# A conv, attention and expert kernel: every engine's steps of a turn in a newly searched order

## The diff under test

The slots of most steps are changed, and with them the order on each engine. No step is added or taken away, and `SPAN` stays. In the diff, cut to its core, the numbers of a line are the slots of the step's repeats; the steps left out on TensorE, ScalarE, VectorE and GpSimd are changed in the same manner.

```diff
     ("clear", tuple((k,) for k in range(OPENED)), 0, dict(
-        sp=(0, 0, 17.24, 118.4, 121.84, 122.26, 122.68, 126.97, 127.07, 130.43, 131.23, 131.54, 131.8,))),
+        sp=(0, 13.076, 17.389, 22.191, 126.99, 130.43, 130.543, 132.132, 134.131, 134.682, 135.756, 140.146,
+            140.459,))),
     ("tx", GROUPS_OF_ROWS, 0, dict(
-        pe=(1.99, 6.42, 9.46, 9.62, 10.24, 10.34, 14.89, 23.93, 25.28, 25.61, 28.13, 31.41, 32.09, 33.21,),
+        pe=(1.99, 6.194, 6.528, 9.221, 11.105, 11.701, 13.375, 23.876, 24.172, 24.764, 31.41, 31.75, 32.09,
+            33.21,),
...
     ("raw_free", ((0, 0), (0, 1), (1, 0), (1, 1)), 0, dict(
-        sp=(15.52, 15.8, 15.93, 46.62,))),
+        sp=(6.683, 9.88, 133.722, 137.951,))),
...
     ("cv", CONV_BATCHES, 0, dict(
-        pe=(57.29, 62.98, 82.72, 94.73, 103.22, 107.54, 129.95, 137.06,),
-        act=(64.53, 68.79, 87.6, 105.73, 108.1, 112.45, 142.5, 150.85,))),
+        pe=(60.709, 62.98, 82.72, 94.73, 103.22, 106.118, 130.727, 139.259,),
+        act=(64.53, 68.79, 85.175, 103.825, 110.159, 114.176, 144.875, 150.85,))),
     ("tok", ((),), 0, dict(
-        sp=(140.16,))),
+        sp=(148.985,))),
...
-    ("route_d", ((),), 2, dict(
-        dve=(0.41,))),
+    ("route_d", ((),), 1, dict(
+        dve=(156.454,))),
...
     ("b_ld", dict(
-        sp=(0.02, 5.06, 16.07, 18.26, 26.5, 45.55, 48.57, 114.22, 117.66, 121.94, 133.67, 156.57,))),
+        sp=(0.02, 0.831, 34.445, 46.698, 71.205, 98.303, 107.589, 122.53, 127.02, 128.725, 140.772, 155.52,))),
...
     ("b_sc", dict(
-        pool=(4.99, 15.46, 30.68, 44.83, 68.16, 79.67, 97.51, 115.38, 122.58, 129.79, 154.86, 159.11,))),
+        pool=(5.359, 15.829, 43.049, 45.247, 68.529, 80.039, 97.879, 108.879, 109.183, 109.412, 109.488,
+            159.083,))),
```

More of the change, by code:

```diff
@@ L97 @@
     ("clear", tuple((k,) for k in range(OPENED)), 0, dict(
-        sp=(0, 0, 17.24, 118.4, 121.84, 122.26, 122.68, 126.97, 127.07, 130.43, 131.23, 131.54, 131.8,))),
+        sp=(0, 13.076, 17.389, 22.191, 126.99, 130.43, 130.543, 132.132, 134.131, 134.682, 135.756, 140.146,
+            140.459,))),
     ("tx", GROUPS_OF_ROWS, 0, dict(
-        pe=(1.99, 6.42, 9.46, 9.62, 10.24, 10.34, 14.89, 23.93, 25.28, 25.61, 28.13, 31.41, 32.09, 33.21,),
-        act=(11.16, 11.28, 11.41, 12.17, 12.42, 13.82, 15.49, 27.34, 30.95, 32.05, 32.54, 34.07, 34.22, 35.54,))),
+        pe=(1.99, 6.194, 6.528, 9.221, 11.105, 11.701, 13.375, 23.876, 24.172, 24.764, 31.41, 31.75, 32.09,
+            33.21,),
@@ L102 @@
+        act=(10.859, 10.939, 11.098, 11.689, 13.295, 14.995, 15.965, 31.276, 31.534, 32.09, 32.485, 32.952,
+            34.22, 35.54,))),
     ("raw_free", ((0, 0), (0, 1), (1, 0), (1, 1)), 0, dict(
-        sp=(15.52, 15.8, 15.93, 46.62,))),
+        sp=(6.683, 9.88, 133.722, 137.951,))),
     ("stats", tuple((i, k) for i in range(2) for k in range(4)), 0, dict(
-        dve=(17.52, 25.99, 29.83, 34.98, 38.52, 42.94, 45.01, 46.91,))),
+        dve=(17.52, 25.99, 29.83, 34.98, 37.925, 42.94, 45.01, 46.91,))),
@@ L106 @@
     ("gs", ((),), 0, dict(
-        pe=(48.03,),
-        act=(3.75,),
-        dve=(49.74,))),
+        pe=(47.153,),
+        act=(10.78,),
+        dve=(49.65,))),
     ("gs_end", ((),), 0, dict(
-        dve=(49.82,))),
+        dve=(51.701,))),
     ("norm", tuple((r,) for r in range(4)), 0, dict(
-        act=(55.26, 61.23, 78.96, 96.55,))),
+        act=(55.654, 61.624, 79.354, 96.944,))),
     ("cv", CONV_BATCHES, 0, dict(
-        pe=(57.29, 62.98, 82.72, 94.73, 103.22, 107.54, 129.95, 137.06,),
@@ L116 @@
-        act=(64.53, 68.79, 87.6, 105.73, 108.1, 112.45, 142.5, 150.85,))),
+        pe=(60.709, 62.98, 82.72, 94.73, 103.22, 106.118, 130.727, 139.259,),
+        act=(64.53, 68.79, 85.175, 103.825, 110.159, 114.176, 144.875, 150.85,))),
     ("tok", ((),), 0, dict(
-        sp=(140.16,))),
+        sp=(148.985,))),
     ("yt", BATCHES, 0, dict(
-        pe=(151.55, 155.26, 156.93, 167.76, 171.89, 173.73, 178.35,),
-        dve=(164.35, 165.43, 168.95, 169.94, 175.83, 177.45, 180.76,))),
+        pe=(152.969, 155.26, 156.93, 166.921, 173.361, 175.201, 178.35,),
@@ L122 @@
+        dve=(166.074, 166.197, 167.402, 169.94, 175.83, 177.45, 179.738,))),
     ("ln_m", tuple((0, b) for b in range(NB)), 1, dict(
-        dve=(8.47, 9, 13.66, 14.2, 16.35, 21.81, 22.05,))),
+        dve=(8.741, 9.286, 9.816, 13.66, 16.856, 22.176, 22.697,))),
     ("ln_x", tuple((0, b) for b in range(NB)), 1, dict(
-        dve=(9.92, 12.05, 14.74, 19.13, 20.74, 22.89, 23.43,))),
+        dve=(9.92, 12.05, 14.74, 19.13, 19.581, 22.89, 23.43,))),
     ("ln_sq", tuple((0, b) for b in range(NB)), 1, dict(
-        act=(11.55, 14.87, 16.48, 20.33, 22.6, 24.63, 26.72,))),
+        act=(12.298, 14.87, 16.48, 20.33, 22.6, 25.934, 27.12,))),
@@ L128 @@
     ("ln_v", tuple((0, b) for b in range(NB)), 1, dict(
-        dve=(13.12, 15.81, 19.66, 21.28, 23.96, 25.36, 29.19,))),
+        dve=(13.12, 15.81, 18.562, 19.66, 23.96, 25.36, 29.19,))),
     ("ln_r", ((0,),), 1, dict(
-        dve=(30.35,))),
+        dve=(30.186,))),
     ("ln_c", tuple((0, b) for b in range(NB)), 1, dict(
-        dve=(33.26, 33.8, 34.34, 35.36, 41.4, 47.6, 48.64,))),
+        dve=(33.26, 33.935, 34.475, 35.495, 41.535, 47.446, 47.6,))),
     ("k", BATCHES, 1, dict(
-        pe=(34.68, 39.04, 39.54, 43.61, 46.18, 49.44, 50.94,),
+        pe=(34.68, 38.059, 40.005, 43.61, 46.18, 49.44, 50.94,),
@@ L136 @@
         dve=(37.85, 40.49, 41.93, 45.9, 48.5, 53.33, 54.75,))),
     ("qv", HALVES, 1, dict(
-        pe=(33.9, 35.29, 37.22, 40.33, 41.38, 42.83, 44.23, 45.29, 46.79, 48.67, 50.83, 52.11, 53.2, 53.58,),
-        act=(35.11, 36.78, 37.85, 38.92, 40.53, 42.71, 44.23, 44.97, 45.72, 46.08, 46.43, 51.09, 56.21, 57.23,),
-        dve=(35.89, 40.12, 41.03, 42.47, 44.54, 45.54, 46.44, 48.14, 49.66, 52.96, 55.77, 59.05, 60.78, 62.52,))),
+        pe=(33.9, 35.29, 37.22, 40.33, 41.38, 42.83, 44.23, 45.29, 46.91, 48.79, 50.95, 53.32, 53.7, 53.815,),
@@ L141 @@
+        act=(39.045, 39.643, 39.941, 42.71, 43.005, 43.053, 44.662, 46.271, 52.24, 53.378, 54.516, 56.33, 57.35,
+            57.635,),
+        dve=(35.89, 40.12, 41.03, 43.74, 44.54, 45.54, 46.44, 48.14, 49.78, 53.08, 55.89, 59.17, 60.9, 62.64,))),
     ("qs", BATCHES, 1, dict(
-        dve=(54.4, 56.14, 57.68, 59.41, 61.15, 62.89, 64.39,))),
+        dve=(54.4, 56.14, 57.68, 59.41, 61.15, 62.89, 63.456,))),
     ("kmax", ((),), 1, dict(
-        dve=(57.55,))),
+        dve=(54.937,))),
     ("exp", ((0,), (1,)), 1, dict(
-        act=(57.92, 65.89,))),
+        act=(57.458, 66.23,))),
@@ L147 @@
     ("kt", BATCHES, 1, dict(
-        pe=(61.83, 62.65, 67.09, 69.7, 71.48, 73.26, 73.71,),
-        act=(63.65, 64.19, 70.02, 72.13, 72.31, 75.26, 75.84,))),
+        pe=(61.83, 62.65, 67.09, 69.389, 71.169, 72.949, 73.71,),
+        act=(63.65, 64.19, 70.02, 72.13, 72.31, 75.84, 76.216,))),
     ("ksum", ((),), 1, dict(
-        dve=(66.61,))),
+        dve=(64.643,))),
     ("cx", BATCHES, 1, dict(
-        pe=(67.91, 68.8, 70.59, 71.93, 74.16, 76.22, 77.29,),
-        dve=(69.13, 70.59, 72.08, 72.46, 77.35, 77.74, 78.12,))),
+        pe=(67.91, 68.8, 70.59, 71.93, 74.16, 77.29, 77.616,),
@@ L155 @@
+        dve=(68.6, 70.59, 72.08, 72.46, 77.35, 77.74, 78.12,))),
     ("qn", BATCHES, 1, dict(
-        dve=(69.33, 70.82, 73.7, 77.61, 79.93, 81.24, 85.13,),
-        pool=(68.8, 69.44, 70.57, 71.71, 77.46, 83.8, 86.49,))),
+        dve=(66.512, 70.82, 73.7, 77.61, 79.93, 81.585, 85.13,),
+        pool=(70.184, 71.839, 71.924, 75.805, 76.517, 79.163, 84.672,))),
     ("m", ((),), 1, dict(
         pe=(79.2,),
-        dve=(79.07,))),
+        dve=(79.688,))),
     ("qb", BATCHES, 1, dict(
-        pe=(75.05, 78.19, 79.4, 81.19, 88.99, 90.79, 91.97,),
@@ L163 @@
-        act=(76.41, 79.87, 82.18, 82.44, 91.39, 92.87, 93.98,))),
+        pe=(75.05, 77.689, 79.709, 81.499, 89.299, 91.469, 92.224,),
+        act=(76.592, 79.369, 81.679, 81.744, 90.889, 93.494, 97.916,))),
     ("out", BATCHES, 1, dict(
-        pe=(80.29, 80.8, 88.62, 90.3, 91.47, 93.43, 101.42,),
-        dve=(82.44, 82.98, 91.39, 91.66, 92.57, 98.17, 103.01,))),
+        pe=(80.29, 80.8, 88.62, 90.277, 91.447, 93.7, 95.159,),
+        dve=(82.44, 82.98, 88.665, 91.93, 92.84, 98.44, 103.28,))),
@@ L169 @@
     ("ln_x", tuple((1, b) for b in range(NB)), 1, dict(
-        dve=(83.87, 85.67, 93.11, 95.26, 99, 100.07, 105.64,))),
+        dve=(83.87, 85.67, 93.11, 94.713, 99, 99.742, 106.238,))),
     ("ln_sq", tuple((1, b) for b in range(NB)), 1, dict(
-        act=(82.31, 93.46, 94.85, 98.59, 103.77, 106.85, 107.42,))),
+        act=(82.31, 88.045, 99.186, 100.828, 102.471, 104.047, 104.175,))),
     ("ln_v", tuple((1, b) for b in range(NB)), 1, dict(
@@ L175 @@
     ("ln_r", ((1,),), 1, dict(
-        dve=(109.6,))),
+        dve=(108.971,))),
     ("ln_c", tuple((1, b) for b in range(NB)), 1, dict(
-        dve=(111.21, 111.74, 112.28, 115.26, 115.8, 116.82, 119.74,))),
```

(63 more changed lines are left out.)

## The program it belongs to

```python
x = x + relu(conv3x3(group_norm(x), binary_kernel))           # 64 -> 64 channels
t = tokens(x)                                                 # 32 x 3136 x 64
t = t + attn(layer_norm(t))       # 8 heads of 8; keys softmax over 3136 positions,
                                  # queries softmax over the 8 channels of a head;
                                  # context = K V^T, att = context^T Q, out = Wr att + br
t = t + ffn(layer_norm(t))        # gate to 8 experts, top 2, softmax of the two;
                                  # each expert 64 -> 256 (gelu) -> 64, weighted sum
```

## The kernel as it stood

| | before |
|---|---|
| time, median of 3 runs | 3026.66 us |
| the profiled execution: its time | 3030.93 us |
| the profiled execution: its span | 3029.2 us |
| PE (TensorE) busy | 2621.2 us, 87% |
| DVE (VectorE) busy | 2241.7 us, 74% |
| ACT (ScalarE) busy | 1870.6 us, 62% |
| POOL (GpSimd) busy | 1798.8 us, 59% |
| DMA traffic | 358.84 MB, mean 118 GB/s |

### Its profile

The page is one execution under the profiler, slowest core; times in us unless marked ns, Lnnn a source line. Parts: engine busy times, 40 slices in busy tenths (PEclk is TensorE's granted clock), DMA queues, the critical chain, the costliest instruction groups (busy, mean ns, idle before and its releaser), DMA issues.

```text
span 3029.2 us, 59798 instructions
## 1 busy us (share of the span) xinstructions
PE 2621.2 (87%) x19582; PEld 1461.8 (48%) x19582; DVE 2241.7 (74%) x5086; ACT 1870.6 (62%) x3378; POOL 1798.8 (59%) x1781
## 2 busy tenths in 40 slices
PE   3786786889999999999999999999999977659996
PEld 2454454545454545454555544454545443226664
DVE  3588888887878888787979797878888876324443
ACT  2254353456767677676766676767676755537774
POOL 0014354537575757575757667575757575767776
PEclk7897887989999999999999999999999997979998
DMA  7924142241625343443535252625352422236662
GB/s 152 220 97 113 47 111 79 88 141 54 179 77 167 90 153 105 138 122 124 134 100 157 87 155 58 184 63 166 91 159 76 135 71 64 83 105 183 174 165 72
DMA packets 358050, 358.84 MB, mean 118 GB/s; under 512 B 247403, under 2 KB 273142, under 8 KB 351920
## 3 DMA queue, kind: packets, MB, share of 16 engines
q1 hardware_dynamic: 305776, 276.21, 34.2%
q0 software_dynamic: 51968, 78.81, 7.8%
HBM read 268.47 MB, written 151.99 MB: 139 GB/s over the span
## 4 chain that ended last, share of the span: by engine, by line
DVE 33%; PE 31%; issue 13%; POOL 9%; ACT 9%; SPq 3%; DMA 1%; POOLq 0%; DVEq 0%; ACTq 0%
PE psum L1007 9%; POOL out L795 7%; PE psum L1097 3%; PE psum L1030 3%; ACT xpad L838 3%; PE psum L1076 2%; POOL rows L789 2%; PE psum L1060 2%; PE psum L1106 2%; DVE QT L1348 2%; ACT h_sb L914 1%; DVE lnv L1277 1%; PE psum L1022 1%; DVE y_w L1582 1%; ACT xpad L863 1%
## 5 line engine op out<-in xcount | busy, mean ns | idle before, releaser
L789 POOL DMA_INDIRECT rows<-R,place_at x784 | 797.9, 1018 | 394.6 <-issue 276.1
L795 POOL DMA_INDIRECT out<-o_sb,xb x624 | 648.0, 1039 | 436.0 <-DVE o_sb L1588 235.8
L1007 PE MATMUL psum<-xpad,conv_w 128*64 128x392 f32 x3072 | 535.7, 500 | 23.9 <-ACT xpad L838 23.6
L914 ACT ACTIVATE h_sb<-psum,wb 128x512 f32<-128x512 f32 x624 | 394.5, 684 | 178.9 <-PE psum L1097 163.1
L1007 PEld LDWEIGHTS psum<-xpad,conv_w 128*64 128x64 f32 x3072 | 218.5, 137 | 333.0 <-issue 332.4
L1097 PE MATMUL psum<-xts,wb 64*128 64x512 f32 x1248 | 360.9, 655 | 20.2 <-ACT h_sb L914 19.9
L1106 PE MATMUL psum<-h_sb,wb 128*64 128x512 f32 x1248 | 326.5, 619 | 23.5 <-ACT h_sb L914 18.2
L771 POOL TENSOR_TENSOR QT<-QT,q_sum 112x512 f32<-112x512 f32 x112 | 120.9, 1094 | 282.1 <-DVE q_sum L1535 281.6
L795 POOL DMA_INDIRECT out<-o_sb,xpad x216 | 219.8, 1018 | 83.8 <-issue 69.8
L1030 PE MATMUL psum<-WT,conv_y 128*112 128x256 f32 x896 | 226.8, 391 | 30.6 <-DVE QT L1510 23.1
L863 ACT COPY xpad<-psum 128x448 f32<-128x448 f32 x224 | 135.9, 650 | 135.7 <-PE psum L994 134.0
(11 more groups left out here) (223 smaller groups left out, 5214.3 us busy)
## 6 DMA issues: line engine op xcount, KB each, us to landing
rows<-rows SPq DMA_DIRECT2D x236, 264.0 KB, 7.6
xb<-rows SPq DMA_DIRECT2D x156, 264.0 KB, 2.8
wb<-w_of SPq DMA_DIRECT2D x156, 258.5 KB, 3.3
R<-w_of SPq DMA_DIRECT2D x108, 258.5 KB, 2.9
x_tok<-in_x SPq DMA_DIRECT2D x16, 1568.0 KB, 6.6
raw<-in_x SPq DMA_DIRECT2D x32, 448.0 KB
xpad<-rows SPq DMA_DIRECT2D x108, 132.0 KB
raw<-in_x SPq DMA_DIRECT2D x32, 440.0 KB
```

Source lines behind the costliest of these rows:

```text
L789: pool.indirect_dma_start(rows[:, :], bass.IndirectOffsetOnAxis(ap=place_at[:, j:j + 1], axis=0), R[:, j, :], None) \
L795: pool.indirect_dma_start(out_rows, bass.IndirectOffsetOnAxis(ap=block_rows[:, t, COL_ID:COL_ID + 1].bitcast(U32), axis=0), tokens[:, t, : ...
L914: act.activation(h_sb[:, e, q, :], psum[:, HB0 + e, :], ACT.Gelu, bias=w2b[:, i, e, 2 * C + q:2 * C + q + 1]).then_inc(S["h_ready"], 1)
L1007: ins = pe.matmul(dst[64 * i:64 * i + 64, 0:CBL], conv_w[:, t, :], xpad[:, i, r0:r0 + CROWS, dx:dx + HW], start=(t == 0), stop=(t == 5))
```

## Forecast, written ahead of the run

The prediction took TensorE to set the pace, with about 8.9 us idle a turn; 1 us less in each of 13 turns gave 3026.66 - 13 = 3014 us, range 2980 to 3040 us.

## Timing with the edit

New time over old: 1.0132, so slower.

The changed kernel takes 3064.84 us (median of 4 runs, 3062.67 to 3071.28) against 3027.18 us before (median of 4): a ratio of 1.0132, with a 95% interval of 1.0119 to 1.0145. It is slower by 38 us. The ratios of the experiments are also to the kernel before, run anew beside each group of them. The profiled execution's span is 3063.4 us, 34.2 us more than before.

A forecast was written before the change was run, and what follows sets the result against it.

The forecast's parts named there:

- the sum: Whole run: about 1 us of TensorE's 8.9 us idle time goes in each of 13 turns, 3026.66 - 13 = 3014 us.
- TensorE's short waits: Middle turns: about 8.9 us idle a turn in many short waits, which reordered neighbouring steps cut by about 1 us.
- The wait for the masking: Largest TensorE wait line in the middle turns: 11.9 us over some nine turns, 1.3 us a turn, open to shrinking.
- TensorE's busy time and its full clock: Middle of the run: TensorE busy for 151.12 us in a stretch of 160 us, at the full granted clock.
- That SyncE's moves bring nothing: SyncE's image and block loads put later in the turn: its waits are slack, so almost nothing gained by themselves.
- The way to the slower side: Late in the turn, raw loads, clears and block loads crowd, block rows land late: 1.5 us in 13 turns, 3046 us.
- That TensorE sets the pace: Middle turns of 161.24 us: TensorE sets the pace, so a new order wins only from its 8.9 us idle time.

## Afterwards

### Why the prediction was wrong

**The main cause.** The change put one row scatter of GpSimd ahead of the fourth of the seven multiplies that normalise the queries. VectorE's masking of the attention's context, a two-operand operation in SBUF, then is held up by the scatter and by the multiply behind it, and takes 1.9 us instead of 0.86 us in each turn; TensorE waits 2.3 instead of 1.3 us for it, and in many turns its clock falls at that place, which costs up to 3.2 us more. With that one multiply moved back ahead of the scatter in the changed kernel, the time fell from 3064.84 to 3043.92 us (1.0057 of before instead of 1.0132), which is 21 of the 38 us. With it moved behind the scatter in the kernel before, and nothing else changed, the time rose from 3026.29 to 3061.93 us (1.0115).

**The step that failed: the sum, which took 1 us of TensorE's idle time off each turn and left all else as it was.** The prediction expected TensorE's short waits, 8.9 us a turn, to shrink by about 1 us in each of 13 turns, since neighbouring steps of TensorE, ScalarE and VectorE changed places, and gave 3014 us. Three terms came out otherwise in a full turn:

- The short waits were exchanged, not won. From 900 to 2400 us that for VectorE's queries fell from 10.8 to 0.2 us, and a line for ScalarE's hidden values rose from 6.0 to 21.6 us; all lines but the masking's make 68.1 us before and 66.3 us after.
- The wait for the masking, the largest line before, went from 11.9 to 21.8 us in nine turns. With it TensorE's idle time rose from 8.9 to 10.0 us a turn; with the one multiply moved back it is 9.0 us. The prediction named this line as one that could shrink and did not ask what could lengthen the masking itself. It says nothing of GpSimd, whose order was changed too.
- TensorE's busy time and its full clock were taken as fixed. With the clock held, the same matmuls keep it busy for 153.6 us after against 152.4 us before, and the clock falls in seven of ten full turns after, in one before.

Those ten turns take 34 us more in all. By these rows an estimate is 11 us for the masking, 13 us for the longer busy time, and 10 us for the clock.

**That SyncE's moves bring nothing: right.** With SyncE's old order alone put back, the changed kernel took 3069.09 us (1.0148, interval 1.0126 to 1.0169, against 1.0119 to 1.0145 for the change). SyncE's wait for the transposes fell by 100 us from 900 to 2400 us and bought nothing.

**The way to the slower side: wrong mechanism.** It was to be block rows that land late, 3046 us. TensorE waits for no load in the changed kernel from 900 to 2400 us. Such a wait is near, though: with eight row scatters of GpSimd taken behind the multiplies, a block load came 9.8 us late in each turn and the kernel took 3188.23 us.

**That TensorE sets the pace: too simple.** In a turn where the clock holds it is busy for 152.4 of 161.2 us before and 153.6 of 163.6 us after. The chain of waits after runs through GpSimd's scatters (40% of it from 1500 to 1700 us in their two lines). A nearly full engine is delayed all the same by a late operand that it needs in its fixed order.

**What stays open.** Some 17 us (1.0057) are left with that multiply back in place, and 14 us (1.0047) with GpSimd's whole old order. In a turn where the clock holds this is 162.6 us against 161.2 us before. TensorE's idle time is as before there (9.0 against 8.9 us), so the rest stands in its busy time: 153.6 us with its new order, and 152.4 us with its old one, in the kernel before as well as with the one multiply moved behind the scatter in it. No run put TensorE's order alone back, and why the same matmuls take longer is not shown. A rival reading is GpSimd: the 54 scatters from routing to the first multiply take 73.3 us after against 71.7 us before, and the rest of such a turn is no longer than it was once the masking is short (89.3 against 89.5 us). Against it, three turns of the changed kernel with the same granted clock (0.99) take 165.1, 165.0 and 164.9 us, though the scatters took 72.4 us at the first and at least 73.3 us at the others; and with VectorE's old order alone put back the scatters took 72.0 to 72.7 us and the kernel 3075.6 us, no less than the changed one. No run took the scatters' overlaps away.

### What to carry to other kernels

When the order of steps is searched by a model, ask of each swap which two engines now run side by side: the length of VectorE's masking, which reads two operands from SBUF, hung on what GpSimd did beside it. A single step moved by one place in its list cost 36 us here, since it stood in front of an operand that TensorE needed at once, in every turn. And before moving work out of the way on an in-order engine, look at what the next step in its list waits for; the eight scatters moved aside only gave GpSimd time to stand still.

### What the runs showed of the hardware

A VectorE operation that waits for GpSimd can lose to the next GpSimd instruction as well. The masking started at 2368.07 us under a row scatter that ended at 2368.69 us; a multiply started 0.03 us later, and the masking ended 0.16 us behind that one. In nine turns it took 1.55 to 1.91 us so, and 0.51 to 0.86 us where only the multiply was in its way. With no GpSimd instruction beside it, at the last pair of the kernel before, it took 0.29 us:

```profile
2497.60 0.29 DVE L1550 TENSOR_TENSOR ctx_m<-ctx_s,head_mask 128x128 f32<-128x128 f32 x1
```

The Trainium skill, page "SBUF — State Buffer", section "Who interferes with whom", says that a VectorE instruction with two SBUF inputs contends with a GpSimd instruction that reads SBUF; the traces agree, with 0.86 us beside a multiply against 0.29 us alone. The same section says that the order of issue, and not the shape of the operation, decides who blocks; here the masking has the earlier start in the record than the multiply (2368.07 against 2368.72 us) and ends behind it, so the record's start of a waiting VectorE operation does not show that it has the ports.

GpSimd is held up the other way round. The time of its scatters in the whole run, before and after (line, count, busy time, mean in ns, idle time before):

```profile
L789 POOL DMA_INDIRECT rows<-R,place_at x784 | 797.9, 1018 | 394.6 <-issue 276.1
L795 POOL DMA_INDIRECT out<-o_sb,xb x624 | 648.0, 1039 | 436.0 <-DVE o_sb L1588 235.8
```

```profile
L794 POOL DMA_INDIRECT rows<-R,place_at x784 | 808.2, 1031 | 401.7 <-issue 278.1
L800 POOL DMA_INDIRECT out<-o_sb,xb x624 | 664.5, 1065 | 457.1 <-DVE o_sb L1593 261.8
```

The same scatters take 10.3 + 16.5 = 26.8 us more with nothing but the order changed. From 700 to 2500 us, every scatter of more than 1.1 us (158 before, 237 after) overlaps a VectorE operation with two SBUF operands; those that overlap none, some 400 in each kernel, take at most 1.02 us. Not every scatter with such an overlap is longer: 516 of 674 before are not.

TensorE's clock fell where the masking came late: to 0.57 in one stretch of 5 us after one in which TensorE was busy for 2.44 us. Over 900 to 2400 us the granted clock is 1.00 before and 0.99 after, so a mean hides it; only short stretches show which wait it follows.
